# Graph layer and expert FFN on one core: one transpose over 512 columns in place of two over 256, with the node order interleaved by 4 and not by 8

### Which function is being tuned?

```python
# x: (4096, 128) f32; adj: (4096, 4096) int32 of zeros and ones, about 1 in 500 set, and the diagonal
def gnn(x, adj, weight, bias):
    a = adj.astype(x.dtype)
    deg = jnp.sum(a, axis=1, keepdims=True)
    x1 = a @ x / deg
    return jnp.concatenate([x1, x], axis=1) @ weight + bias

def ffn(x, Wr, br, W1, b1, W2, b2, gamma, beta):        # 8 experts, 2 are chosen for all tokens
    logits = jnp.mean(x, axis=1) @ Wr + br
    ...                                                 # softmax, capacity, top 2, softmax
    h = gelu(jnp.einsum('nd,edf->enf', xf, W1) + b1[:, None, :])      # 128 -> 256
    y = jnp.einsum('enf,efd->end', h, W2) + b2[:, None, :]            # 256 -> 128
    out = jnp.einsum('ne,end->nd', w_dense, y).reshape(B, S, D)
    return layer_norm(out + x, gamma, beta)

x = x + gnn(layernorm(x), adj, weight, bias)
x = x + ffn(layernorm(x)[None], Wr, br, W1, b1, W2, b2, gamma, beta)[0]
```

### What was edited?

The interleave of the node order goes from 8 to 4 in the views of x, of the matrix and of the output. A tile's rows of the matrix then lie 4 rows (64 KB) apart and not 8 (128 KB), a partition's contiguous piece of x is 4 rows of 512 B and not 8, and the words that one transpose reads lie side by side. A transpose now takes 512 columns in one instruction where two took 256 each. TensorE waits twice in a tile, before products 0 and 16, where it waited four times; in the last tile it waits a third time before product 24.

```diff
-    E4, E8 = 4, 8
+    E4 = 4
...
-        x_q = x.rearrange("(q h b a e) f -> h q a b (e f)", q=Q, h=2, a=L, e=E8)
-        out_t = out.rearrange("(q b a e) f -> b e q a f", q=Q, a=L, e=E8)
-        adj_v = adj.rearrange("(m b c e) (q s) -> b e q c m s", m=Q, c=L, e=E8, q=Q)
+        x_q = x.rearrange("(q h b a e) f -> h q a b (e f)", q=Q, h=2, a=L, e=E4)
+        out_t = out.rearrange("(q b a e) f -> b e q a f", q=Q, a=L, e=E4)
+        adj_v = adj.rearrange("(m b c e) (q s) -> b e q c m s", m=Q, c=L, e=E4, q=Q)
...
             def turn_columns(i, c0, c1):
                 if i >= TURNS:
                     dve.wait_ge(agg_done, i - TURNS + 1)
-                for c in range(c0, c1, QP):
-                    dve.transpose(
-                        adj_t[i % TURNS][:, c // P:(c + QP) // P, :, :].rearrange("p w r e -> p w (r e)").bitcast(U32)
-                        .rearrange("p w (m c) -> p m w c", m=Q),
-                        adj_8[i % SLOTS][:, :, c:c + QP].bitcast(U32).rearrange("p m (a w) -> p m w a", w=2))\
-                        .then_inc(turned, 1)
+                dve.transpose(
+                    adj_t[i % TURNS][:, c0 // P:c1 // P, :, :].rearrange("p b r e -> p b (r e)").bitcast(U32)
+                    .rearrange("p b (m c) -> p m b c", m=Q),
+                    adj_8[i % SLOTS][:, :, c0:c1].bitcast(U32)).then_inc(turned, 1)
...
                 for t in range(T):
-                    if t % (T // 4) == 0:
-                        pe.wait_ge(turned, 4 * i + t // (T // 4) + 1)
+                    if t % (T // 2) == 0:
+                        pe.wait_ge(turned, 2 * i + t // (T // 2) + 1)
+                    if i == LAST and t == 3 * T // 4:
+                        pe.wait_ge(turned, 2 * i + 3)
                     mm = pe.matmul(p_agg[i % 4], adj_t[i % TURNS][:, t // E4, :, t % E4], y_parts[:, t, :],
                                    start=(t == 0), stop=(t == T - 1))
```

More of the change, by code:

```diff
@@ L226, in _ @@
             sp.wait_ge(last_in[1], 16 * Q)
-            sp.wait_ge(turned, 4 * (T - SLOTS + 4))
+            sp.wait_ge(turned, 2 * (T - SLOTS + 4))
             sp.dma_start(w1_all.rearrange("d (e f) -> d e f", e=E), W1.rearrange("e d f -> d e f"))\
@@ L230, in _ @@
             sp.dma_start(w2_all, W2.rearrange("e (c f) d -> f (e c) d", c=NC)).then_inc(w2_in, 16)
-            sp.wait_ge(turned, 4 * (T - SLOTS + 6))
+            sp.wait_ge(turned, 2 * (T - SLOTS + 6))
             sp.dma_start(b2_all, b2.rearrange("e d -> (e d)").partition_broadcast(P)).then_inc(b2_in, 16)
@@ L236, in _ @@
                     sp.wait_ge(result_done, 2 * p + t + 1)
-                    sp.dma_start(out_t[(2 * p + t) // E8, (2 * p + t) % E8], result[s][h][:, t, :]).then_inc(stored[s][h], 16)
+                    sp.dma_start(out_t[(2 * p + t) // E4, (2 * p + t) % E4], result[s][h][:, t, :]).then_inc(stored[s][h], 16)
             for s in range(2):
@@ L310, in load @@
                 if i >= SLOTS:
-                    pool.wait_ge(turned, 4 * (i - SLOTS) + 4)
+                    pool.wait_ge(turned, 2 * (i - SLOTS) + 2)
                 if i == LAST:
@@ L314, in load @@
                         for q in (0, 2, 1, 3):
-                            pool.dma_start(adj_8[s][L * q:L * q + L, :, c0:c1], adj_v[i // E8, i % E8, q][:, :, c0:c1])\
+                            pool.dma_start(adj_8[s][L * q:L * q + L, :, c0:c1], adj_v[i // E4, i % E4, q][:, :, c0:c1])\
                                 .then_inc(landed, 16)
@@ L318, in load @@
                 for q in (0, 2, 1, 3):
-                    pool.dma_start(adj_8[s][L * q:L * q + L, :, :], adj_v[i // E8, i % E8, q]).then_inc(adj_in[s], 16)
+                    pool.dma_start(adj_8[s][L * q:L * q + L, :, :], adj_v[i // E4, i % E4, q]).then_inc(adj_in[s], 16)
             for i in range(4):
```

### What does the profiler show before the change?

How to read it: one execution, slowest core, us unless ns; L and a number is a source line. 1 busy time by engine, 2 the same in 40 slices (tenths; PEclk the granted TensorE clock), 3 DMA queues, 4 the chain that set the end, 5 groups by cost and what they waited for, 6 DMA issues and landing times.

```text
span 244.1 us, 4565 instructions
## 1 busy us (share of the span) xinstructions
PE 203.7 (83%) x1555; PEld 174.5 (71%) x1555; DVE 161.4 (66%) x634; ACT 44.4 (18%) x94; POOL 159.9 (65%) x310
## 2 busy tenths in 40 slices
PE   2376884999999999999877888688989999999960
PEld 0365662888888888887656666566868999999950
DVE  0399998257878868566447655566848576666792
ACT  2034652000010010100100100100126444444400
POOL 8899999999999998865779223111415554455421
PEclk9999998899999999999999999999989999999995
DMA  7999999999999999999999999999690011111111
GB/s 181 230 113 107 105 104 106 107 105 107 105 106 104 107 104 106 107 105 106 105 105 106 106 105 107 104 105 100 124 327 9 3 43 44 41 40 42 39 53 50
DMA packets 27207, 24.23 MB, mean 99 GB/s; under 512 B 3872, under 2 KB 26032, under 8 KB 27184
## 3 DMA queue, kind: packets, MB, share of 16 engines
q0 software_dynamic: 19584, 16.79, 74.3%
q1 hardware_dynamic: 7008, 5.98, 8.7%
q10 hardware_dynamic: 592, 1.18, 1.8%
HBM read 72.17 MB, written 2.10 MB: 304 GB/s over the span
## 4 chain that ended last, share of the span: by engine, by line
PE 37%; DMA 37%; DVE 18%; issue 3%; POOL 2%; ACTq 0%; POOLq 0%; DVEq 0%
DMA adj_home<-in_adj_dram 34%; PE bank L698 15%; PE bank L772 10%; DVE turned_home L447 4%; DVE y_parts L466 4%; DMA x_res<-in_x_dram 3%; PE bank L754 3%; PE bank L755 3%; DVE x_res L468 3%; PE bank L757 3%; DVE bn L412 2%; PE bank L719 2%; POOL adj_home L319 1%; DVE mv L415 1%; DVE x_res L480 1%
## 5 line engine op out<-in xcount | busy, mean ns | idle before, releaser
L698 PE MATMUL bank<-y_parts,turned_home 128*128 128x257 f16 x1024 | 120.8, 276 | 16.8 <-DVE turned_home L447 13.4
L698 PEld LDWEIGHTS bank<-y_parts,turned_home 128*128 128x128 fp8e4 x1024 | 100.1, 99 | 34.8 <-issue 15.7
L319 POOL DMA_DIRECT2D adj_home<-in_adj_dram x124 | 68.6, 566 | 0.2 <-issue 0.2
L447 DVE STREAM_TRANSPOSE turned_home<-adj_home 128x256 uint32<-128x256 uint32 x128 | 48.7, 418 | 29.8 <-DMA adj_home<-in_adj_dram 29.8
L357 POOL TENSOR_TENSOR var<-mv,eps_const 128x1 f32<-128x1 f32 x32 | 6.2, 194 | 41.5 <-DVE mv L496 41.4
L772 PEld LDWEIGHTS bank<-adj_home,turned_home 128*128 128x128 f32 x256 | 30.6, 192 | 1.0
L772 PE MATMUL bank<-adj_home,turned_home 128*128 128x128 f32 x256 | 30.7, 275 | 0.0
L264 ACT ACTIVATE xn_hi<-bank 128x512 fp32r<-128x512 f32 x7 | 4.2, 598 | 130.3 <-PE bank L707 130.3
L293 ACT ACTIVATE turned_home<-bank,b_sel 128x512 f32<-128x512 f32 x32 | 21.3, 689 | 25.2 <-PE bank L757 23.3
L679 PE MATMUL bank<-wg,xs 128*128 128x256 f32 x64 | 17.3, 418 | 5.7 <-DVE x_res L468 4.2
L359 POOL TENSOR_TENSOR rstd<-var,neg_half 128x1 f32<-128x1 f32 x32 | 17.8, 557 | 2.5
(11 more groups left out here) (100 smaller groups left out, 225.8 us busy)
## 6 DMA issues: line engine op xcount, KB each, us to landing
adj_home<-in_adj_dram POOLq DMA_DIRECT2D x124, 128.0 KB, 28.3
out_dram<-adj_home SPq DMA_DIRECT2D x32, 64.0 KB
x_res<-in_x_dram SPq DMA_DIRECT2D x4, 256.0 KB, 5.6
x_res<-in_x_dram ACTq DMA_DIRECT2D x4, 256.0 KB, 8.4
adj_home<-in_L_ffn_W_dram SPq DMA_DIRECT2D x1, 1024.0 KB, 6.3
adj_home<-in_L_ffn_b_dram SPq DMA_DIRECT2D x1, 512.0 KB, 9.6
adj_home<-in_adj_dram POOLq DMA_DIRECT2D x4, 64.0 KB, 41.7
adj_home<-in_adj_dram POOLq DMA_DIRECT2D x8, 32.0 KB, 41.1
```

The lines of the kernel that those rows point to most:

```text
L319: pool.dma_start(adj_8[s][L * q:L * q + L, :, :], adj_v[i // E8, i % E8, q]).then_inc(adj_in[s], 16)
L447: dve.transpose(adj_t[i % TURNS][:, c // P:(c + QP) // P, :, :].rearrange("p w r e -> p w (r e)").bitcast(U32) .rearrange("p w (m c) -> p ...
L698: mm = pe.matmul(p_agg[i % 4], adj_t[i % TURNS][:, t // E4, :, t % E4], y_parts[:, t, :], start=(t == 0), stop=(t == T - 1))
```

### How fast was the old version?

| | before |
|---|---|
| time, median of 3 | 245.75 us |
| profiled execution | 245.94 us, span 244.1 us |
| TensorE busy | 203.7 us (83%) |
| VectorE busy | 161.4 us (66%) |
| GpSimd busy | 159.9 us (65%) |
| ScalarE busy | 44.4 us (18%) |
| transposes of the adjacency matrix, L447 | 128, busy 48.7 us, mean 418 ns |
| idle on VectorE ahead of them | 29.8 us, ended by the load of the matrix |
| adjacency matrix, share of the chain that ended last | DMA 34% |

### Faster or slower?

New time over old: 1.0057, so slower.

The changed kernel takes 246.69 us (median of 5, 246.54 to 247.26) against 245.31 us (244.63 to 245.94) for the kernel before in the same comparison. The ratio is 1.0057, with a 95% interval of 1.0038 to 1.0078: slower by about 1.4 us.

A forecast was written before the change was run, and what follows sets the result against it. The prediction took the adjacency load to bound the kernel between 41 and 168 us. It summed 245.75 + 0.27 (TensorE's later start) + 0.3 (smaller x pieces) to some 246.3 us, range 245.0 to 247.7.

The forecast's parts named there:

- a later start of TensorE: After the last full tile lands, TensorE waits for 512 turned columns, not 256: about 0.27 us later, most reaching the end.
- x read in smaller pieces: Loads of x in 2 KB, not 4 KB, pieces: the adjacency stream ends 0.3 to 0.6 us later, counted as 0.3.
- the new distance: Adjacency loads: pieces stay 4 KB read and only lie at another distance from each other; nothing counted.
- the strongest way to a faster kernel: Rows 64 KB apart read one per cent faster over the 127 us stream: about 245.0 us; chance of faster 0.13.
- the load of the matrix set the pace up to 168 us: Between 41 and 168 us the kernel runs at the adjacency load's pace; shortening VectorE's work there does not move the end.
- VectorE's saving: Two transposes taking 0.77 us become one of 0.65 us: some 7 us over 64 pairs, nearly all inside load waits.

### Why the forecast number held and its reasons did not

The forecast was 246.3 us and the measured time is 246.69 us. The direction was right, but neither of the two terms that made up the forecast rise (0.27 us for a later start of TensorE and 0.3 us for x read in smaller pieces) is the cause, and the rise itself was 1.4 us (245.31 to 246.69) where 0.57 us had been forecast from a start of 245.75 us. So the number is close partly by luck: a start 0.44 us too high made up for some of what was missing, and two costs that did not appear stood in for one that was counted at nothing.

- **The main cause.** The change made the loads read the adjacency matrix in another order: a tile's rows lie 64 KB apart in HBM and not 128 KB, and every 4 tiles, not every 8, the loads pass on to another block of rows. The stream of these loads then stumbles. With only the view of the matrix changed, the kernel took 246.47 us against 245.43 us (ratio 1.0066, interval 1.0041 to 1.0091), as much as the whole change, 1.0057. With the rows 16 KB apart it took 248.46 us (1.0126). Of the new distance the prediction said "I count nothing", and it named it as the strongest way to a faster kernel, at 245.0 us. That is the step that failed: the new order of the matrix loads cost about 1 us by the medians, and the closer rows made the kernel slower, not faster.
- **Where the time is lost.** The usual matrix packet of 1 KB took 173 ns in every kernel, so the pace between the stumbles is the same. In the four traces with rows 64 KB apart 423 packets after the first 20 us took over 200 ns, all of them around the passage from one block of 128 neighbouring rows (4 tiles) to the next; in the three traces with rows 128 KB apart none did.
- **What bounds the kernel.** The prediction had the load of the matrix set the pace up to 168 us; that was right, and it is why a stumble delays the end. In the kernel before VectorE sat idle 2.16 us ahead of the last full tile, waiting for the load. In the second trace of the changed kernel that tile landed at 169.57 us, in its first at 167.84; from there to the end it took 74.8 and 74.9 us. So the difference between these two executions of one kernel arose in the stream.
- **x in 2 KB pieces, counted as 0.3 us.** Wrong: with this alone the kernel took 244.62 against 245.43 us (ratio 0.9987, interval 0.9969 to 1.0006). The first tile of x was in use at 9.55 us in the changed kernel and at 9.78 before.
- **TensorE's later start after the last full tile, counted as 0.27 us.** The size was right (0.59 us became 0.85 us), but "most of this reaches the end" was wrong. VectorE, with less to do, began on the last parts of the last tile sooner after that landing (5.91 us after it and not 6.08), and the 0.21 us that TensorE had waited for before its last 16 products went away. From the landing to the last of these products it took 8.43 us, before 8.55 us. With the single transpose alone, in the old node order, the kernel took 245.15 us (ratio 0.9998, interval 0.9980 to 1.0015).
- **VectorE's saving, estimated at 0.65 us a transpose and 7 us in all.** A transpose of 512 columns took 0.70 us and all transposes together fell from 48.7 to 45.0 us, by 3.7 us: about half of the saving estimated. It was rightly put off the path: the idle time ahead of the transposes grew by 1.7 us, and no time was gained.
- **The Trainium skill.** Its page "DMA: Bandwidth & Descriptors", section "Latency and other measured facts", reports for copies between HBM tensors that row pitches of 2, 4 and 8 MiB run slower than one of 512 KiB. It offers channel aliasing as an inference. Our runs have the rows of a tile 16 to 128 KB apart and go the other way: the closer the rows, the longer the kernel took. For this kernel the measurement decides, and that rule can't be carried down to these distances.

What stays open is why. The distance of the rows within a tile and the order from tile to tile changed together in each of these kernels, so it is not shown which of the two brings the slow packets. Nothing here says what in the memory they meet.

### What carries over to other kernels?

When a kernel runs at the pace of a load, the view that the load reads by is part of its cost even if the number, the size and the destination of its pieces stay the same; a reordering made for another engine's sake has to be timed with the load's view changed alone. Instructions merged on an engine that waits for that load gave nothing here. And before two traces are compared, look whether each profiled execution lies inside its kernel's timed ones: here the slower kernel's trace was the shorter by 1.4 us.

### What did the runs show of the hardware?

- With pieces of 4 KB read by DMA, four transfers to a tile, the kernel took longer the closer a tile's rows lay: 245.43 us at 128 KB, 246.47 us at 64 KB and 248.46 us at 16 KB. It comes as single late tiles (from 90 us on 5.1 to 6.0 us for a tile that otherwise takes 5.01), not as a lower pace. The slow packets in them (over 200 ns, up to 1468 ns, where the usual one took 173 ns) come around the passage from one block of 128 neighbouring rows to the next. At 128 KB there are no slow packets after 20 us, and yet a tile can be late: with the single transpose alone one took 5.26 us, and while it was read a packet of 16 KB with instructions took 974 ns of a DMA engine.
- TensorE's clock at the start of the expert stage differs between traces, whichever part was changed: at the lower level (1.2 GHz) in two of eight (before; the new order with two transposes), at the higher one (2.4 GHz) in six. It costs about 1.0 us: from the landing of the last full tile to the end it took 75.9 and 76.0 us, and 74.8 to 75.0 us in the others. The three kernels with one load in another order and two transposes kept the full clock, so the number of transposes alone does not decide it. Nor does a dip of TensorE's busy time alone: in the kernel before it was 0.58 and 0.73 us busy in two microseconds and then fell to the lower level, and with the rows 64 KB apart in the matrix alone it was 0.57 and 0.66 us busy from 179 to 181 us and kept the clock. What decides it is open. The times of the kernel before fall into two groups (244.45 to 245.02 us and 245.41 to 245.92 us), about 1 us apart; that fits this cost, but that the clock makes the groups is not shown.
